# Small per-batch steps of a masked pairwise-ReLU graph layer placed at other chunks

## The diff under test

Five moves. The size of x is transposed into `pv` (the bank of the back-projection) and not into `pa`, in PE's program between chunk 2 and the back-projection, and DVE reduces x for it behind sum 0 and not behind chunk 2. PE transposes the mask behind chunk 6 and not chunk 5, and waits first for DVE's reduction of the transposed sizes. DVE counts lanes behind sum 6 (chunk 6), and the power of two moves from there to behind sum 4 (chunk 5). PE counts lane slots behind chunk 8 of the fourth graph and not behind chunk 7. The one-time steps of the start (transposing W1, centring W2) move to a later graph.

```diff
@@ ACT, batch @@
-                    if isinstance(b, int) and b == 0:
-                        copy_w_ut()
...
                     set_u(b, q, 4)
+                    if isinstance(b, int) and b == 1:
+                        copy_w_ut()
@@ DVE, power_of_two @@
                 dve.wait_ge(size_t_ready, n + 1)
-                nc.vector.tensor_reduce(most_x[:], pa[0:G, 0:N], AX.X, ALU.max).then_inc(top_done, 1)
+                nc.vector.tensor_reduce(most_x[:], pv[0:G, P:P + N], AX.X, ALU.max).then_inc(top_done, 1)
@@ DVE, batch @@
                         if c in BY_DVE:
                             sum_chunk(b, q, c)
+                        if later and (gi, c) == (0, 0):
+                            size_of_x(n + 1, 1 - p)
                         if c == BARE:
                             bare_chunk(b, q)
...
-                        if isinstance(b, int) and (b, c) == (1, 3):
+                        if isinstance(b, int) and (b, c) == (2, 1):
                             add_u_back()
...
                         if later and (gi, c) == (0, 3):
                             make_mask(n + 1, 1 - p)
-                        if later and (gi, c) == (0, 2):
-                            size_of_x(n + 1, 1 - p)
+                        if later and (gi, c) == (0, 6):
+                            count_lanes(n + 1, 1 - p)
                         if later and (gi, c) == (0, 5):
-                            count_lanes(n + 1, 1 - p)
-                        if later and (gi, c) == (0, 6):
                             power_of_two(n + 1)
@@ PE @@
             def transpose_mask(n):
                 wait(pe, z_done, G * (n - 1) - 1)
-                if isinstance(n, int) and n == 1:
-                    pe.wait_ge(w_ut_done, 1)
+                wait(pe, top_done, 6 * n + 1 if not isinstance(n, int) or n > 0 else 0)
                 pe.wait_ge(mask_done, n + 1)
...
-            def transpose_size(n, b):
+            def transpose_size(n):
                 pe.wait_ge(size_done, n + 1)
-                wait(pe, low_done, b + 1)
-                pe.transpose(pa[:, 0:P], pad[:], ident[:]).then_inc(size_t_ready, 1)
+                pe.transpose(pv[:, P:2 * P], pad[:], ident[:]).then_inc(size_t_ready, 1)
@@ PE, batch @@
-                        if isinstance(b, int) and (b, c) == (0, 2):
+                        if isinstance(b, int) and (b, c) == (1, 2):
                             transpose_w_u()
-                        if isinstance(b, int) and (b, c) == (1, 2):
+                        if isinstance(b, int) and (b, c) == (2, 1):
                             project_u_back()
+                        if later and (gi, c) == (0, 2):
+                            pe.wait_ge(slot_l_done, n + 1)
+                            transpose_size(n + 1)
...
-                        if later and (gi, c) == (0, 5):
+                        if later and (gi, c) == (0, 6):
                             transpose_mask(n + 1)
-                        if later and (gi, c) == (0, 6):
-                            transpose_size(n + 1, b + 1)
...
-                        if later and (gi, c) == (3, 7):
+                        if later and (gi, c) == (3, 8):
                             count_lane_slots(n + 1, 1 - p)
-                        if c == 8 and later and gi == 0:
-                            pe.wait_ge(top_done, 6 * (n + 1) + 1)
                         if c == 8 and after:
                             transpose_sum(b - 1, 1 - q, *((p, gi - 1) if gi else (1 - p, G - 1)))
```

More of the change, by code:

```diff
@@ L845, in sum_lanes @@
                 if isinstance(n, int) and n == 1:
-                    pe.wait_ge(centre_done, 1)
+                    pe.wait_ge(w_ut_done, 1)
                 pe.matmul(pv[:, 0:G], below_b[:], lanes_b[:], start=True, stop=True)
@@ L958, in transpose_w_u @@
             def transpose_w_u():
-                pe.wait_ge(slot_l_done, 1)
+                pe.wait_ge(slot_done, 2)
                 for t in range(2):
@@ L966, in project_u_back @@
                 pe.wait_ge(w2_centred, 5)
-                pe.wait_ge(slot_done, 2)
+                pe.wait_ge(lane_done, 2)
                 pe.matmul(pv[0:F + 1, 0:F], w_ut[:, 0], w2_top[:], start=True, stop=False)
@@ L1022, in _ @@
             count_neighbours(0)
-            transpose_size(0, -1)
+            pe.wait_ge(slot_done, 1)
+            transpose_size(0)
+            pe.wait_ge(top_done, 1)
             sum_lanes(0, 0)
@@ L1045, in batch @@
                             transpose_x(b + 1, p_next, gi_next, n if gi_next else n + 1)
-                        if isinstance(b, int) and (b, c) == (0, 2):
+                        if isinstance(b, int) and (b, c) == (1, 2):
                             transpose_w_u()
-                        if isinstance(b, int) and (b, c) == (1, 2):
+                        if isinstance(b, int) and (b, c) == (2, 1):
                             project_u_back()
+                        if later and (gi, c) == (0, 2):
+                            pe.wait_ge(slot_l_done, n + 1)
+                            transpose_size(n + 1)
                         if c == 2 and known_above(b, 1):
+                            if isinstance(b, int) and b == 2:
+                                pe.wait_ge(centre_done, 1)
                             if later and gi == 1:
```

## What the kernel has to compute

```python
mask = (adj > 0.0).astype(x.dtype)
W1a, W1b = (W1[:F], W1[F:])
xj_proj = x @ W1a
diff = x[:, :, None, :] - x[:, None, :, :]
h = jax.nn.relu(xj_proj[:, :, None, :] + diff @ W1b + b1)
hm = jnp.einsum('bjkh,bjk->bjh', h, mask)
deg = jnp.sum(mask, axis=-1)
out = hm @ W2 + deg[..., None] * b2
# then: layernorm(x + out)
```

## The kernel as it stood

| what | value |
|---|---|
| median of 3 runs | 1506.4 us |
| the profiled execution's own time, its span | 1510.68 us, 1508.9 us |
| PE busy | 1367.2 us (91%) |
| DVE busy | 1279.6 us (85%) |
| ACT busy | 1256.2 us (83%) |
| POOL busy | 1249.9 us (83%) |
| granted PE clock | 0.997 of full speed |
| chain that ended last, by engine | PE 35%, ACT 25%, issue 19%, DVE 13%, POOL 6% |
| PE at L917 (sums transposed) waiting for DVE L600 (top_x, the step right behind the reduction that frees `pa`) | 11.7 us in 21 places |
| ACT at L425 (set u) waiting for DVE L708 (bare chunk) | 76.4 us in 92 places |

### One profiled run, no edit

One profiled execution on the slowest core, in us unless ns is written; L12 is line 12 of the kernel. 1 busy time (PEld: TensorE's weight loads), 2 busy tenths in 40 slices (PEclk: granted clock), 3 DMA queues, 4 the chain that ended last, 5 costly groups with the idle time before them and its releaser, 6 DMA issues.

```text
span 1508.9 us, 43659 instructions
## 1 busy us (share of the span) xinstructions
PE 1367.2 (91%) x13327; PEld 1160.4 (77%) x13327; DVE 1279.6 (85%) x2134; ACT 1256.2 (83%) x2562; POOL 1249.9 (83%) x1229
## 2 busy tenths in 40 slices
PE   5899999999898999999999899998999989999897
PEld 3777778777777877778787787777777777787776
DVE  6998888988888988888988889888988888898884
ACT  4888888888888888888888888888888888888786
POOL 2888889888888888888888888888888888888786
PEclk9999999999999999999999999999999999999998
DMA  1000000000000000000000000000000000000000
GB/s 32 6 12 16 15 15 16 7 12 15 15 14 8 16 11 15 15 16 7 11 16 14 15 11 12 11 15 16 14 8 12 14 15 15 13 10 11 9 5 6
DMA packets 52778, 19.46 MB, mean 13 GB/s; under 512 B 36099, under 2 KB 52612, under 8 KB 52612
## 3 DMA queue, kind: packets, MB, share of 16 engines
q1 hardware_dynamic: 52612, 16.94, 4.5%
HBM read 12.73 MB, written 4.19 MB: 11 GB/s over the span
## 4 chain that ended last, share of the span: by engine, by line
PE 35%; ACT 25%; issue 19%; DVE 13%; POOL 6%; ACTq 1%; DVEq 0%; SPq 0%; POOLq 0%; DMA 0%
PE D L943 18%; ACT D L425 8%; ACT relu L432 7%; DVE run L691 5%; PE D L953 3%; PE pa L903 3%; ACT slot L405 3%; DVE pick L681 2%; POOL total L345 2%; PE pa L919 2%; DVE pick L669 2%; DVE above L629 1%; POOL half L347 1%; PE pv L929 1%; PE pv L928 1%
## 5 line engine op out<-in xcount | busy, mean ns | idle before, releaser
L943 PE MATMUL D<-uv,pick 128*128 128x192 f16 x8192 | 824.9, 246 | 58.4 <-ACT D L425 36.6
L943 PEld LDWEIGHTS D<-uv,pick 128*128 128x128 bf16 x8192 | 682.2, 98 | 172.1 <-issue 64.1
L425 ACT ACTIVATE D<-minus_u 128x768 f32<-128x768 f32 x640 | 519.8, 813 | 130.5 <-DVE relu L708 76.4
L691 DVE SCALAR_TENSOR_TENSOR run<-D,run 128x768 f32<-128x768 f32 x512 | 486.0, 949 | 42.4 <-PE D L943 39.9
L432 ACT ACTIVATE relu<-D 128x768 f32<-128x768 f32 x384 | 308.9, 805 | 85.3 <-PE D L943 77.3
L345 POOL TENSOR_TENSOR total<-total,relu 128x384 f32<-128x384 f32 x256 | 305.2, 1213 | 88.1 <-ACT relu L432 79.8
L339 POOL TENSOR_TENSOR total<-relu 128x384 f32<-128x384 f32 x256 | 269.1, 1072 | 59.9 <-DVE relu L708 49.3
L674 DVE TENSOR_SCALAR pick<-slot 128x2048 bf16<-128x2048 bf16 x256 | 247.7, 969 | 0.0
L691 DVE SCALAR_TENSOR_TENSOR run<-D,empty 128x768 f32<-128x768 f32 x128 | 122.2, 955 | 92.9 <-ACT empty L456 44.2
L352 POOL TENSOR_TENSOR half_l<-relu 128x384 f32<-128x384 f32 x128 | 128.3, 1002 | 58.5 <-ACT relu L432 58.4
L347 POOL TENSOR_TENSOR half<-total 128x384 f32<-128x384 f32 x128 | 162.9, 1273 | 10.0
(11 more groups left out here) (149 smaller groups left out, 1793.5 us busy)
## 6 DMA issues: line engine op xcount, KB each, us to landing
adj_in<-in_adj_dram SPq DMA_DIRECT2D x32, 256.0 KB, 2.8
x_in<-in_x_dram SPq DMA_DIRECT2D x32, 128.0 KB, 2.2
out_dram<-y SPq DMA_DIRECT2D x128, 32.0 KB, 1.5
w1a<-in_L_gnn_W_dram SPq DMA_DIRECT2D x1, 48.0 KB
w1b<-in_L_gnn_W_dram SPq DMA_DIRECT2D x1, 48.0 KB
w_top<-in_L_gnn_W_dram SPq DMA_DIRECT2D x1, 24.0 KB
w_low<-in_L_gnn_W_dram SPq DMA_DIRECT2D x1, 24.0 KB
w_uv<-in_L_gnn_b_dram SPq DMA_DIRECT2D x1, 0.8 KB
```

Of the source, the lines that this page charges most:

```text
L425: nc.scalar.activation(D[buffer(c)][:, :, 0:H], minus_u[q][:].unsqueeze(1).to_broadcast([P, CS, H]), ACT.Copy, scale=-1.0).then_inc(u_set, 1)
L691: return nc.vector.scalar_tensor_tensor(out=run[q][:], in0=D[buffer(c)][:, :, 0:H], scalar=0.0, in1=with_, op0=ALU.max, op1=op)
L943: last = pe.matmul(d[:, PER_BANK * k + s, 0:H], one_hot, uv[q][:, t, H:2 * H], start=False, stop=not alone and s == PER_BANK - 1 and t == ...
```

## Measured

Slower: a run takes 1.8% more time than it did.

The changed kernel took 1535.04 us (median of 4 runs, 1528.95 to 1536.94) against 1506.43 us before (1503.25 to 1507.24): a ratio of 1.0182, 95% interval 1.0164 to 1.0200, or 28.6 us. The two profiled executions have spans of 1508.9 and 1533.1 us, so 24.2 us of it can be looked for in the traces.

What follows compares the result with a forecast made beforehand. No single engine was taken to fill the span (PE 91%, DVE 85%, ACT 83% busy); the waits ending last count. About 0.2 us net per batch, times 31, takes 6 us off 1506.4: 1500 us, 1489 to 1509 holding 8 times in 10.

Steps and rivals of the forecast that it cites:

- Fourth graph: End of each batch: the ninth chunk ahead of the lane-slot count fills PE's wait for mask_l, winning 0.3 us per batch.
- First graph: First graph of each batch: gains and losses from the moved steps put at zero, within 0.4 us either way.
- the power of two, 1.03 us, takes the place of the counting, 1.9 us: DVE ahead of the first graph's seventh sum: a shorter step replaces a longer one, sum up to 0.9 us sooner.
- The 0.41 us ahead of the bare chunk: First graph: the size of x moves ahead of the bare chunk, so u for chunk 5 comes 0.4 us later.
- Chunk 7 starts 0.4 us later, waiting for most_x: First graph: the mask's transposes now wait for most_x, read behind chunk 4's sum, so chunk 7 starts some 0.4 us later.
- The way to the other side: First graph: 0.41 us reaches PE undiminished and chunk 7 waits for most_x; 0.5 us per batch lost against 0.3 won, 1512 us.

## Review

### Why the prediction was wrong

The forecast was a gain of 6 us, 1500 us, and the measured time is 1535.04 us, outside the range of 1489 to 1509 us. Two things caused the loss. Counting the lane slots behind the ninth chunk makes PE wait 1.4 us longer for code each time the loop branches back, and two small VectorE writes of the power of two fell into GpSimd's additions, where they take 0.8 to 1.0 us each in place of 0.2. Each was shown by taking it away (23.6 and 25.4 us), and neither stood in the forecast.

**Fourth graph: "0.3 us won per batch behind the batch boundary".** The wait for mask_l did go, and where no back-edge follows the fourth graph fell from 11.27 to 10.79 us, even more than forecast; with this move alone, though, the next first graph gave 0.46 us of it back. The step that failed is that all batch boundaries were taken as alike. Every second one is the loop's back-edge, where PE fetches 16 KB of instructions. With the lane slots counted behind the ninth chunk this fetch starts 0.44 us behind the start of the branch instead of 0.95 us ahead, and the branch takes 2.96 us on average in place of 1.51 us; PE stands still for 2.9 us in place of 1.3, and in 8 of 13 passes its clock drops to 1.2 GHz around it. That move alone, put into the kernel before, gave 1528.61 us; the changed kernel with the slots back behind chunk 7 in the batches at the back-edge alone took 1511.40 us, 23.6 us less. Why the order of the two steps moves the start of the fetch stays open: one more wait of PE in front of the branch did not bring it forward (1549.77 us). The 1.43 us that PE stood on "issue" at a back-edge was in the timeline of the kernel before, and it was not read. The Trainium skill, page "Runtime: NRT & Kernel Launch", section "Instruction fetch mechanics", says that instructions are refilled in blocks of 16 KiB and that a taken branch to a block that isn't in the window has to wait for its fetch. The traces agree on the block (2.33 MB in 142 packets) and on the wait (1.5 or 3.0 us).

**First graph: "the power of two, 1.03 us, takes the place of the counting, 1.9 us, so the seventh sum comes up to 0.9 us sooner".** The power of two is the term that was mis-sized: in its new place it takes 2.64 us (223.61 to 226.25 in the trace of batch 4), and the seventh sum of that graph came 1.04 us later (8.05 us behind the first sum, 7.01 before). Its length had been read in its old place, where its writes took 0.21 us each in all 32 batches; behind sum 4 it falls on GpSimd's additions. The two 4 by 4 writes of the scales have medians of 0.82 and 1.04 us there, and 58 of the 64 end within 0.06 us of a GpSimd instruction's end. With the two writes alone moved behind the counting of lanes the kernel took 1509.67 us, 25.4 us less than as changed. With both causes away the seventh sum of batch 4 came 6.14 us behind the first, 0.87 us sooner than before: the 0.9 us of the forecast, had the writes kept their length. The Trainium skill, page "SBUF — State Buffer", section "SBUF: two separate sides", has the rule: VectorE and GpSimd share a port pair, and an instruction that takes it (of VectorE one in a 2-port perf mode, or one with two SBUF inputs against a GpSimd instruction that reads SBUF) locks the other engine out for its whole length. The trace agrees on the lock, though it doesn't show which kind a write of the scales is: a write started at 225.29, next to a pair of GpSimd additions that ended at 226.31, and it ended at 226.32. The 1.9 us of counting in the prediction's sum held the same delay already (the comparison that writes `above`, one of its three instructions, took 1.06 us in that batch, against 0.26 us at its fastest). I read a collision as the price of the step.

**"The 0.41 us ahead of the bare chunk comes through to u for chunk 5".** Right for the even batches: in batch 4, with no lowered clock near, u for chunk 5 starts 3.05 us behind the first sum, 2.72 us before. In odd batches it came 0.45 us later (4.01 us, 3.56 before), but as late with the lane slots alone moved, so there the step added nothing. It cost little: the next sum came 0.14 us later in batch 4 (3.21 us, 3.07 before), and with this step left in place and the other two causes away the kernel took 1481.40 us.

**"Chunk 7 starts 0.4 us later, waiting for most_x".** Wrong, and to the good side: PE's wait for most_x was only 3.2 us in 5 places. The mask escaped a collision of its own with GpSimd (mean 0.52 us in place of 1.04 us), so the sum and the reduction behind it came sooner.

**The way to the other side**, 1512 us, was built from the bare chunk and most_x. The direction came true, the mechanism not.

The moves as such were worth more than forecast: with both costs away the kernel is 26.5 us faster than before. They were lost to one place in front of a branch and to two tiny instructions in the wrong slot.

### What to carry to other kernels

Look at a loop's back-edge as a stretch of its own: the branch's own line tells how long the sequencer stands there, and a step moved in the last microseconds before it has to be checked in passes with and without the branch. When a VectorE step is moved, compare the shortest and the longest time of each of its instructions, in the old place and in the new: where they differ several times over for the same shape, as here (0.41 and 1.09 us for the mask, 0.26 and 1.06 us for `above`), look at GpSimd's timeline beside it, since the time may belong to GpSimd's schedule and not to the step. A step that is short in its old place, as the writes were, can be long in the new one. Then try the moves one at a time, since here a gain of 26 us lay under 54 us of loss.

### What the runs showed that was not expected

- The start of an instruction fetch depends on the order of engine instructions in the last graph of the loop: 0.95 us ahead of the branch with the lane slots ahead of the ninth chunk, 0.35 to 0.44 us behind it in all four kernels that have them behind it. Late is the usual place: away from the back-edge the fetch starts 1.08 us (median) behind the branch that ends each graph, and so it does at the back-edge with the slots late (0.8 to 1.7 us in the changed kernel). With the kernel before deprived of its branch hint on PE an early fetch still comes, 0.81 us ahead, but a second one follows in each pass (154 transfers in place of 142 in all) and the branch takes 3.6 us.
- A VectorE write of 16 numbers can cost 1.04 us (0.21 us alone), as long as GpSimd's addition of 128 by 384 numbers (1.0 us).
- PE's clock at the back-edge: with branches of 1.5 us the granted clock stayed at 2.4 GHz through the loop; with branches of 3.0 us it fell to 1.2 GHz in 8 of 13 passes of the changed kernel, in most of them when PE was busy again. The first graphs behind a fall took 12.8 us on average, the others 11.8 us: about 0.5 us per even first graph over all.
- The second graph became 0.4 to 0.5 us shorter once the scales were written late, in both kernels that have it. In both, ScalarE had set u for its second chunk 0.5 us earlier against the graph's first sum, and the bare chunk started 0.4 to 0.5 us sooner; no run took this apart.
